# A four-layer graph network on eight cores: the turns of four engines and the PSUM banks are put in another order

**Trace summary.** How to read it: one execution, slowest core, us unless ns; L and a number is a source line. 1 busy time by engine, 2 the same in 40 slices (tenths; PEclk the granted TensorE clock), 3 DMA queues, 4 the chain that set the end, 5 groups by cost and what they waited for, 6 DMA issues and landing times.

```text
span 124.2 us, 2602 instructions; the slowest of 8 cores (119.9 to 124.2 us)
## 1 busy us (share of the span) xinstructions
PE 114.5 (92%) x838; PEld 107.4 (87%) x838; DVE 88.5 (71%) x251; ACT 73.2 (59%) x197; POOL 51.9 (42%) x109
## 2 busy tenths in 40 slices
...
DMA packets 3497, 3.09 MB, mean 25 GB/s; under 512 B 507, under 2 KB 3100, under 8 KB 3484
## 3 DMA queue, kind: packets, MB, share of 16 engines
...
...
## 4 chain that ended last, share of the span: by engine, by line
PE 72%; issue 6%; DVE 6%; ACT 5%; DMA 4%; POOL 4%; SPq 1%; ACTq 0%; POOLq 0%; DVEq 0%
PE psum L714 14%; PE psum L727 11%; PE psum L721 7%; PE psum L732 7%; PE psum L733 6%; PE psum L737 6%; PE psum L707 6%; PE psum L875 5%; PE psum L747 5%; DMA adj_tr<-adj_t 4%; PE psum L919 2%; POOL y L339 1%; PE psum L812 1%; ACT scores L652 1%; DVE state L461 1%
## 5 line engine op out<-in xcount | busy, mean ns | idle before, releaser
L346 POOL TENSOR_TENSOR state_lo<-state,state_hi 128x256 fp32r<-128x256 f32 x20 | 15.2, 762 | 32.7 <-ACT state_hi L619 32.7
L732 PE MATMUL psum<-m_hi,gate_hi 128*128 128x256 f32 x60 | 18.9, 316 | 0.7 <-ACT r_gate L632 0.6
L733 PE MATMUL psum<-m_hi,gate_lo 128*128 128x256 f32 x60 | 16.7, 280 | 0.0
L737 PE MATMUL psum<-m_lo,gate_hi 128*128 128x256 f32 x60 | 16.5, 286 | 0.0
L732 PEld LDWEIGHTS psum<-m_hi,gate_hi 128*128 128x128 f32 x60 | 11.3, 189 | 1.3 <-ACT r_gate L632 0.8
L875 PE MATMUL psum<-rh,gate_u 128*128 128x256 f32 x40 | 12.3, 388 | 0.0
L627 ACT ACTIVATE m_hi<-psum 128x256 fp32r<-128x256 f32 x20 | 7.5, 382 | 7.3 <-PE psum L721 7.2
L733 PEld LDWEIGHTS psum<-m_hi,gate_lo 128*128 128x128 f32 x60 | 11.4, 189 | 0.1
L443 DVE SCALAR_TENSOR_TENSOR rh<-r_gate,state 128x256 f32<-128x256 f32 x20 | 9.2, 461 | 3.1 <-ACT r_gate L632 2.9
L449 DVE SCALAR_TENSOR_TENSOR kept<-z_gate,state 128x256 f32<-128x256 f32 x20 | 9.5, 474 | 2.7 <-ACT z_gate L636 2.6
L324 POOL TENSOR_TENSOR rstd<-var_eps,minus_half 128x2 f32<-128x2 f32 x16 | 11.1, 695 | 0.4
...
## 6 DMA issues: line engine op xcount, KB each, us to landing
...
```

The costliest lines, as they stand in the source:

```text
L346: pool.tensor_tensor(state_lo[g], state[g], state_hi[g].bitcast(F32), ALU.subtract).then_inc(state_lo_set, 1)
L732: pe.matmul(out, gate_hi[:, which, :], v_hi, start=start, stop=False, skip_group_check=True)
L733: return pe.matmul(out, gate_lo[:, which, :], v_hi, start=False, stop=False, skip_group_check=True)
L737: return pe.matmul(out, gate_hi[:, which, :], v_lo, start=False, stop=False, skip_group_check=True)
```

**Starting point.**

| | us |
|---|---|
| median of 3 runs | 123.79 |
| lowest, highest | 123.58, 124.75 |
| the profiled execution's own time | 125.95 |
| its span, core 5, the slowest | 124.2 |
| spans of the other cores | 119.9 to 122.7 |
| TensorE busy on core 5 | 114.5 (92%) |
| VectorE, ScalarE, GpSimd busy | 88.5, 73.2, 51.9 |

**Task.**

```python
h = jnp.maximum(_layernorm(x, axis=-1), 0.0)
x = x + _L0_gnn_ref(h, adj, adj, Theta1, bias)          # Chebyshev hops of order 2, relu
h = jnp.maximum(_layernorm(x, axis=-1), 0.0)
x = x + _L1_gnn_ref(h, adj, adj, ..., 5)                # gated unit, 5 steps
h = jnp.maximum(_layernorm(x, axis=-1), 0.0)
x = x + _L2_gnn_ref(h, a, adj, adj)                     # attention, norm over all scores
h = jnp.maximum(_layernorm(x, axis=-1), 0.0)
x = x + _L3_gnn_ref(h, adj, adj, weight_1)              # hops adj h, adj^2 h, adj^3 h

def step(h, _):                                         # of layer 1
    m_in = jnp.einsum('nm,bmd->bnd', in_matrix, h)
    m_out = jnp.einsum('nm,bmd->bnd', out_matrix, h)
    av = jnp.concatenate([m_in, m_out], axis=-1)
    u3 = h @ u3_w.T + u3_b
    z = jax.nn.sigmoid(av @ w3_w.T + w3_b + u3)
    r = jax.nn.sigmoid(av @ w4_w.T + w4_b + u3)
    hv = jnp.tanh(av @ w5_w.T + w5_b + (r * h @ u5_w.T + u5_b))
    h = (1.0 - z) * h + z * hv
    return (h, None)
```

**Change tried.** Every operation stays, with the same operands. The four lists VECTOR, SCALAR, TENSOR and POOL are put in another order, and the TensorE turns take other banks. Of what moves, these are the parts spoken of below:
- start: norm0:0 stands ahead of adj_lo on VectorE, turn0:0 ahead of power0 on TensorE, h0_hi:0 ahead of bias_hi on ScalarE; `warm`, one small Exp, moves from the head of ScalarE's list to a place behind state_hi:1.2
- between the layers: power2 stands between w4_low:3.3 and w34:3.3 (before: ahead of w4_low:3.3); more turns stand ahead of turn2:2 and turn3:0; on GpSimd the norms of layers 2 and 3 go ahead of x2_half
- w5 and w34 change places in many steps

The diff, cut; the old list of VectorE, one long line that begins with `stats0:0 adj_lo norm0:0 adj_t_lo bias_lo h0_lo:0`, is left out:

```diff
 VECTOR = """
...
+    stats0:0 norm0:0 adj_lo adj_t_lo stats0:1 h0_lo:0 bias_lo norm0:1 stats0:2 stats0:3 power0_lo h0_lo:1 power1_lo
+    norm0:2 norm0:3 h0_lo:2 x1:0 stats1:0 x1:1 norm1:0 stats1:1 ht_lo:0.0 gate_lo norm1:1 h0_lo:3 m_lo:0.0 x1:2
...
+    nbias_t1:0 rh:2.4 m_lo:3.3 x2:1 top_t0:0 stats2:1 kept:2.4 lift:2.4 nbias_t0:0 state:2.4 inv_t1:0 rh:3.3
+    values_t1:0 inv_t0:0 x2:2 values_t0:0 stats2:2 kept:3.3 lift:3.3 state:3.3 power2_lo spread:1 square:1 ht_lo:3.4
+    variance:1 x3:0 stats3:0 shift:1 m_lo:3.4 scores_t0:1 scores_t1:1 leaky_t0:1 rh:3.4 spread:2 leaky_t1:1 top_t0:1
+    square:2 kept:3.4 lift:3.4 nbias_t0:1 state:3.4 h3_lo:0 variance:2 top_t1:1 x2:3 nbias_t1:1 stats2:3 inv_t0:1
...
"""
 SCALAR = """
-    warm adj_hi adj_t_hi bias_hi h0_hi:0 h0_turned:0 power0_hi hops0_a:0 h0_hi:1 h0_hi:2 power1_hi hops0_b:0
-    h0_turned:1 hops0_b:1 gate_hi h0_turned:2 hops0_a:1 hops0_a:2 h0_hi:3 hops0_b:2 h1_hi:0 state0:0 state_hi:0.0
...
-    m_hi:2.4 z_gate:1.4 state_hi:3.3 cand:1.4 ht_hi:3.3 r_gate:2.4 m_hi:3.3 z_gate:2.4 cand:2.4 power2_hi r_gate:3.3
-    weights_t0:0 weights_t1:0 z_gate:3.3 cand:3.3 h2:1 state_hi:3.4 ht_hi:3.4 tanh:0 m_hi:3.4 r_gate:3.4 h2:2
...
+    adj_hi adj_t_hi h0_hi:0 bias_hi h0_turned:0 hops0_a:0 h0_hi:1 power0_hi h0_turned:1 power1_hi hops0_b:0 h0_hi:2
+    hops0_a:1 hops0_b:1 h0_turned:3 gate_hi h0_turned:2 hops0_a:2 h1_hi:0 hops0_b:2 state0:0 state_hi:0.0 h0_hi:3
...
+    m_hi:0.2 ht_hi:2.1 state_hi:2.1 r_gate:0.2 r_gate:1.1 m_hi:2.1 h1_hi:3 state0:3 z_gate:0.2 cand:0.2 state_hi:3.0
+    r_gate:2.1 z_gate:1.1 cand:1.1 ht_hi:0.3 state_hi:0.3 m_hi:3.0 z_gate:2.1 cand:2.1 m_hi:0.3 state_hi:1.2 warm
+    ht_hi:1.2 r_gate:0.3 r_gate:3.0 state_hi:2.2 m_hi:1.2 ht_hi:2.2 z_gate:0.3 cand:0.3 r_gate:1.2 z_gate:3.0
...
+    state_hi:2.4 r_gate:1.4 m_hi:2.4 z_gate:1.4 ht_hi:3.3 cand:1.4 state_hi:3.3 r_gate:2.4 m_hi:3.3 weights_t1:0
+    z_gate:2.4 cand:2.4 r_gate:3.3 weights_t0:0 power2_hi z_gate:3.3 cand:3.3 h2:1 tanh:0 state_hi:3.4 ht_hi:3.4
+    m_hi:3.4 h2:2 r_gate:3.4 z_gate:3.4 cand:3.4 h3_hi:0 h3_turned:0 weights_t0:1 weights_t1:1 hop_a:0 hop_c:0
...
"""
 TENSOR = """
-    wake@0 power0@1 turn0:0@2 power0_rest hop0_a:0@3 hop0_a_low:0 out0:0@4 power1@5 hop0_b:0@6 turn0:1@7 hop0_a:1@0
-    hop0_b:1@2 out0_hops:0 turn0:2@3 hop0_a:2@1 hop0_a_low:1 out0:1@6 hop0_a_low:2 out0_hops:1 hop0_b:2@7 out0:2@5
-    hop0_a:3@2 turn1:0@4 adj:0.0@3 out0_hops:2 adj_low:0.0 turn0:3@0 hop0_b:3@1 u3:0.0@6 w4:0.0 w4_low:0.0 w5:0.0@7
...
-    adj_low:3.3 w34:2.4 back:1@3 u5:2.4 w4:3.3 power2@0 w4_low:3.3 w5:3.3@1 w34:3.3 back:2@7 u5:3.3 turn2:1@2
-    attend_t0:0@5 column:1@3 turn:3.4@4 attend_t1:0 row:1@0 var:1@7 adj:3.4@6 adj_low:3.4 u3:3.4@1 w4:3.4 w4_low:3.4
-    w5:3.4@2 turn2:2@3 w34:3.4 u5:3.4 column:2@5 turn3:0@4 hop3_a:0@7 back:3@6 var:2@0 attend_t0:1@3 row:2@1 out3:0@2
-    hop3_c:0@5 attend_t1:1 hop3_a_low:0 hop3_b:0@4 out3_a:0 turn2:3@6 out3_b:0 out3_c:0 column:3@0 row:3@5 var:3@1
...
+    wake@0 turn0:0@5 power0@4 hop0_a:0@2 power0_rest hop0_a_low:0 power1@3 turn0:1@0 hop0_a:1@5 out0:0@2 hop0_b:0@1
+    hop0_b:1@7 hop0_a_low:1 out0_hops:0 turn0:3@4 out0:1@6 out0_hops:1 turn0:2@3 hop0_a:2@5 hop0_a_low:2 hop0_b:2@0
+    turn1:0@7 out0:2@3 adj:0.0@6 adj_low:0.0 out0_hops:2 turn1:1@2 u3:0.0@1 w4:0.0 w4_low:0.0 hop0_a:3@6
...
+    adj_low:3.3 w5:2.4@1 w34:2.4 back:1@3 u3:3.3@5 u5:2.4 w4:3.3 w4_low:3.3 power2@4 w34:3.3 back:2@0 w5:3.3@6
+    u5:3.3 turn2:1@1 attend_t0:0@2 attend_t1:0 column:1@0 turn:3.4@7 var:1@2 adj:3.4@4 adj_low:3.4 turn2:2@5 row:1@2
+    u3:3.4@7 w4:3.4 w4_low:3.4 column:2@6 w5:3.4@1 w34:3.4 u5:3.4 row:2@3 turn3:0@0 var:2@6 back:3@2 hop3_a:0@7
+    hop3_a_low:0 hop3_c:0@2 attend_t0:1@0 attend_t1:1 hop3_b:0@2 turn2:3@5 out3:0@6 out3_a:0 column:3@2 out3_b:0
...
"""
 POOL = """
-    pick var_eps0:0 rstd0:0 cheb0 var_eps0:1 var_eps0:2 rstd0:1 rstd0:2 gate_sums var_eps0:3 weights3 rstd0:3
-    var_eps1:0 rstd1:0 var_eps1:1 rstd1:1 state_lo:0.0 var_eps1:2 rstd1:2 state_lo:1.0 state_lo:0.1 state_lo:2.0
+    pick var_eps0:0 rstd0:0 var_eps0:1 rstd0:1 cheb0 var_eps0:2 var_eps0:3 rstd0:2 rstd0:3 gate_sums var_eps1:0
+    rstd1:0 var_eps1:1 rstd1:1 state_lo:0.0 var_eps1:2 rstd1:2 state_lo:1.0 weights3 state_lo:0.1 state_lo:2.0
     state_lo:1.1 state_lo:0.2 var_eps1:3 rstd1:3 state_lo:2.1 state_lo:3.0 state_lo:0.3 state_lo:1.2 state_lo:2.2
-    state_lo:0.4 state_lo:3.1 state_lo:1.3 state_lo:2.3 x2_half:0 var_eps2:0 minus_mean2:0 rstd2:0 norm2:0
-    state_lo:3.2 state_lo:1.4 rs:0 state_lo:2.4 state_lo:3.3 x2_half:1 var_eps2:1 minus_mean2:1 rstd2:1 norm2:1
-    x2_half:2 state_lo:3.4 minus_mean2:2 var_eps2:2 rs:1 rstd2:2 norm2:2 var_eps3:0 minus_mean3:0 rstd3:0 norm3:0 rs:2
-    x2_half:3 var_eps2:3 minus_mean2:3 rstd2:3 norm2:3 var_eps3:1 minus_mean3:1 rstd3:1 norm3:1 rs:3 var_eps3:2
-    minus_mean3:2 rstd3:2 norm3:2 var_eps3:3 minus_mean3:3 rstd3:3 norm3:3
+    state_lo:0.4 state_lo:3.1 state_lo:1.3 state_lo:2.3 var_eps2:0 rstd2:0 minus_mean2:0 norm2:0 state_lo:3.2
+    state_lo:1.4 rs:0 state_lo:2.4 x2_half:0 state_lo:3.3 var_eps2:1 rstd2:1 minus_mean2:1 norm2:1 var_eps2:2
+    rstd2:2 minus_mean2:2 norm2:2 state_lo:3.4 rs:1 minus_mean3:0 x2_half:1 var_eps3:0 rstd3:0 norm3:0 rs:2
+    var_eps2:3 rstd2:3 minus_mean2:3 norm2:3 var_eps3:1 rstd3:1 minus_mean3:1 norm3:1 rs:3 x2_half:3 x2_half:2
+    var_eps3:2 minus_mean3:2 rstd3:2 norm3:2 var_eps3:3 rstd3:3 minus_mean3:3 norm3:3
 """
```

More of the change, by code:

```diff
@@ L45 @@
 VECTOR = """
-    stats0:0 adj_lo norm0:0 adj_t_lo bias_lo h0_lo:0 stats0:1 stats0:2 stats0:3 power0_lo norm0:1 norm0:2 h0_lo:1 h0_lo:2 power1_lo x1:0 gate_lo stats1:0 norm0:3 x1:1 norm1:0 stats1:1 h0_lo:3 ht_lo:0.0 x1:2 norm1:1 m_lo:0.0 stats1:2 ht_lo:1.0 rh:0.0 norm1:2 kept:0.0 lift:0.0 ht_lo:2.0 state:0.0 m_lo:1.0 ht_lo:0.1 rh:1.0 m_lo:2.0 m_lo:0.1 kept:1.0 lift:1.0 rh:0.1 state:1.0 kept:0.1 rh:2.0 lift:0.1 x1:3 state:0.1 ht_lo:1.1 stats1:3 kept:2.0 ht_lo:0.2 lift:2.0 m_lo:1.1 state:2.0 m_lo:0.2 norm1:3 ht_lo:2.1 rh:0.2 ht_lo:3.0 rh:1.1 kept:0.2 m_lo:2.1 lift:0.2 kept:1.1 state:0.2 lift:1.1 rh:2.1 state:1.1 m_lo:3.0 kept:2.1 ht_lo:0.3 lift:2.1 ht_lo:1.2 state:2.1 m_lo:0.3 rh:3.0 rh:0.3 ht_lo:2.2 kept:0.3 lift:0.3 kept:3.0 state:0.3 m_lo:1.2 m_lo:2.2 lift:3.0 ht_lo:0.4 rh:1.2 state:3.0 rh:2.2 kept:1.2 m_lo:0.4 lift:1.2 ht_lo:3.1 state:1.2 kept:2.2 rh:0.4 lift:2.2 state:2.2 kept:0.4 m_lo:3.1 lift:0.4 ht_lo:1.3 state:0.4 ht_lo:2.3 rh:3.1 x2:0 m_lo:1.3 stats2:0 kept:3.1 lift:3.1 m_lo:2.3 state:3.1 rh:1.3 rh:2.3 kept:1.3 ht_lo:3.2 lift:1.3 state:1.3 kept:2.3 m_lo:3.2 spread:0 square:0 lift:2.3 ht_lo:1.4 state:2.3 rh:3.2 variance:0 m_lo:1.4 ht_lo:2.4 shift:0 kept:3.2 lift:3.2 scores_t0:0 rh:1.4 state:3.2 m_lo:2.4 kept:1.4 leaky_t0:0 scores_t1:0 lift:1.4 ht_lo:3.3 state:1.4 rh:2.4 top_t0:0 leaky_t1:0 m_lo:3.3 x2:1 kept:2.4 stats2:1 lift:2.4 nbias_t0:0 top_t1:0 state:2.4 nbias_t1:0 rh:3.3 power2_lo inv_t0:0 x2:2 values_t0:0 kept:3.3 lift:3.3 inv_t1:0 state:3.3 values_t1:0 stats2:2 spread:1 square:1 ht_lo:3.4 variance:1 x3:0 stats3:0 shift:1 m_lo:3.4 scores_t1:1 scores_t0:1 leaky_t1:1 rh:3.4 leaky_t0:1 top_t1:1 top_t0:1 kept:3.4 nbias_t0:1 lift:3.4 nbias_t1:1 state:3.4 spread:2 inv_t0:1 square:2 values_t0:1 h3_lo:0 x2:3 variance:2 stats2:3 inv_t1:1 values_t1:1 shift:2 scores_t0:2 scores_t1:2 leaky_t0:2 x3:1 top_t0:2 stats3:1 nbias_t0:2 leaky_t1:2 top_t1:2 result:0 nbias_t1:2 spread:3 inv_t0:2 square:3 values_t0:2 inv_t1:2 variance:3 values_t1:2 h3_lo:1 shift:3 scores_t0:3 scores_t1:3 leaky_t0:3 x3:2 top_t0:3 leaky_t1:3 nbias_t0:3 stats3:2 top_t1:3 inv_t0:3 nbias_t1:3 values_t0:3 inv_t1:3 values_t1:3 result:1 h3_lo:2 x3:3 stats3:3 h3_lo:3 result:2 result:3
@@ new lines @@
+    stats0:0 norm0:0 adj_lo adj_t_lo stats0:1 h0_lo:0 bias_lo norm0:1 stats0:2 stats0:3 power0_lo h0_lo:1 power1_lo
+    norm0:2 norm0:3 h0_lo:2 x1:0 stats1:0 x1:1 norm1:0 stats1:1 ht_lo:0.0 gate_lo norm1:1 h0_lo:3 m_lo:0.0 x1:2
+    stats1:2 ht_lo:1.0 rh:0.0 norm1:2 kept:0.0 lift:0.0 state:0.0 ht_lo:2.0 m_lo:1.0 ht_lo:0.1 rh:1.0 m_lo:0.1
+    m_lo:2.0 kept:1.0 rh:0.1 lift:1.0 state:1.0 rh:2.0 kept:0.1 lift:0.1 state:0.1 kept:2.0 lift:2.0 ht_lo:1.1
+    state:2.0 ht_lo:0.2 x1:3 stats1:3 m_lo:1.1 m_lo:0.2 ht_lo:2.1 norm1:3 rh:0.2 rh:1.1 m_lo:2.1 ht_lo:3.0 kept:0.2
@@ new lines @@
+    lift:0.2 state:0.2 rh:2.1 kept:1.1 lift:1.1 ht_lo:0.3 state:1.1 m_lo:3.0 kept:2.1 m_lo:0.3 lift:2.1 ht_lo:1.2
+    state:2.1 rh:0.3 rh:3.0 m_lo:1.2 ht_lo:2.2 kept:0.3 lift:0.3 state:0.3 rh:1.2 m_lo:2.2 kept:3.0 lift:3.0
+    ht_lo:0.4 state:3.0 rh:2.2 kept:1.2 lift:1.2 m_lo:0.4 ht_lo:3.1 state:1.2 kept:2.2 rh:0.4 lift:2.2 m_lo:3.1
+    state:2.2 ht_lo:1.3 kept:0.4 lift:0.4 state:0.4 rh:3.1 ht_lo:2.3 x2:0 m_lo:1.3 stats2:0 kept:3.1 lift:3.1
+    m_lo:2.3 state:3.1 rh:1.3 rh:2.3 ht_lo:3.2 kept:1.3 lift:1.3 state:1.3 kept:2.3 lift:2.3 m_lo:3.2 state:2.3
@@ new lines @@
+    spread:0 ht_lo:1.4 square:0 rh:3.2 variance:0 ht_lo:2.4 m_lo:1.4 shift:0 kept:3.2 scores_t0:0 lift:3.2
```

(49 more changed lines are left out.)

21 lines of the change are left out of this document (18 added, 3 removed).

**Estimate beforehand.** TensorE was taken to bound the kernel, busy for 114.5 of 124.2 us. The sum was 123.8 - 1.6 (waits and start) - 0.3 (clock) + 0.4 (table load) + 0.6 (new waits) = 122.9 us, range 120.8 to 125.6 us.

**Effect.** The edit saved 4.2% of the run time.

| | before | after |
|---|---|---|
| median, us | 124.27 | 119.06 |
| lowest, highest | 123.58, 125.01 | 118.90, 119.34 |
| span of the slowest core in the profile | 124.2 (core 5) | 117.2 (core 4) |
| span of the fastest core in the profile | 119.9 | 115.2 |

The ratio is 0.958, 95% interval 0.950 to 0.967: faster by 4.2%, 5.2 us by the medians. The forecast was 122.9 us with a range that ended at 120.8 us. The direction was right; the gain was nearly six times the forecast one (0.9 us, from 123.8 to 122.9).

A forecast was written before the change was run, and what follows sets the result against it.

The forecast's parts named there:

- the term for the waits: Between 84 and 97 us TensorE waits 1.9 us for GpSimd's norms and 0.6 us for r_gate; 1.2 us expected back.
- the term for the clock: Granted clock is low from 12 to 18 and 90 to 100 us; shorter holes return some, counted as 0.3 us.
- the two charges: Time added: 0.4 us for warm's table load delaying the start, 0.6 us for new waits in the dense stretch.
- the start: Ahead of the first product of the adjacencies, norm0:0 and turn0:0 fill part of TensorE's hole: 0.4 us won.

**Why the forecast had the direction right and the size wrong.**

The forecast was 123.8 us less 1.6 us for shorter waits, less 0.3 us for the clock, plus 0.4 us for a later table load, plus 0.6 us for new waits in the dense stretch: 122.9 us. The kernel took 119.06 us against 124.27 us before.

**The main cause.** 4.1 us of the 5.2 us come from the last third of the kernel, where the gated unit of graph 3 ends and the attention and last layers begin. There TensorE takes 30.1 us instead of 34.2 us on the way from w4:3.3 (at about 79 us) to the last layer norm's transpose, turn3:3. With the new order in this part alone the kernel took 121.36 us where the kernel before took 126.02 us. The mechanism is the place of GpSimd's norms relative to what the other engines deliver. Before, GpSimd stood idle for 1.60 us in front of state_lo:3.4 and did norm2:2, the layer 2 norm of graph 2, only behind it. After, norm2:2 goes first, because VectorE has its moments ready earlier: stats2:2 starts 3.4 us behind w4:3.3 instead of 6.2 us (core 5). So the next norm that TensorE needs, norm3:0, starts 9.7 us behind w4:3.3 instead of 12.3 us.

Both sides are needed. With GpSimd's old order of the last third put back in the kernel after, the moments are as early, but norm2:2 waits behind state_lo:3.4 again: TensorE waits 3.4 us for norms instead of 0.7 us, and the kernel took 124.44 us against 124.75 us of the kernel before. With GpSimd's new list alone in the kernel before, the moments come late, state_lo:3.4 is held, and TensorE takes 14.8 us instead of 13.8 us from w4:3.3 to the first transpose of layer 3. That kernel took 127.38 us against 126.02 us, an interval of 0.2% faster to 2.4% slower, and it lost its time ahead of the last third (1.9 us), where its list was new too; over the last third it took 33.7 us, nearly the 34.2 us of before. So the gain is in the fit of GpSimd's order to that of the other three engines. Which of those three lists it needs was not tested.

**Right: where.** The forecast placed the gain at the two ends, named the waits for norms and for r_gate, and read that the dense stretch of the gated unit (adj:0.0 to w4:3.3) could move little. It moved by 0.4 us (58.3 to 57.9). The wait of 0.6 us for r_gate is gone.

**Wrong: the term for the waits.** This is the step that failed most: it gave 1.2 us back between 84 and 97 us, half of the 2.5 us that the list of waits shows. From w4:3.3 to turn3:0, the stretch of these waits, it was 2.7 us. Two things were missed. The list of TensorE's waits names only the last releaser at each stop; the idle time of GpSimd ahead of state_lo:3.4, which lay behind them, stood in GpSimd's own rows. And stalls that leave TensorE "busy", because matmuls overlap, are not in the list of waits at all: in the dense rows a matmul lasts 0.28 us and the next starts 0.12 us behind it, so a short delay between two leaves no idle time. Up to its last matmul TensorE was idle for 5.4 us on core 4 before (117.2 - 111.8 busy) and for 4.8 us on core 1 after (112.4 - 107.6 busy), with 838 matmul records in both, so that most of what went was booked as busy time, lost clock included.

**Wrong: the term for the clock.** It counted 0.3 us and called the rest bound to when data land. That holds at most for the dip at the start. It also priced the later dip at 1.0 us from the window from 90 to 100 us of core 5 alone; there the clock was 0.93 from 100 to 110 us too, so the dip was 1.7 us as on the other cores. This dip, a granted clock of 0.83 on seven of eight cores, was brought on by TensorE's own idle places just before it: with four matmuls on zeros put into them the clock is 1.00 on all cores, and the way through the last layers takes 19.4 us instead of 20.3 us, though the kernel does more work. In the kernel after it is 19.0 us. So the clock was worth 1.0 us, and it comes with the shorter waits, not beside them. The Trainium skill says in "TensorE: Matmul & The Clock Gate", Part 1, that the engine's clock is 1.2 GHz when it is idle and that activity releases it. The run with the filled waits agrees that activity keeps the clock. But it fell here though TensorE was busy for 8.5 to 9.0 us of the 10 us from 80 to 90 us and its longest stops were 1.0 to 1.3 us, so idle time must not be read as one long pause.

**Wrong: the two charges.** `warm` leaves the head of ScalarE's list, and its table load was feared to run behind the wait for adj; it was charged with 0.4 us, half of a delay of 0.8 us. It starts at 0.73 us in both kernels, so there was no charge. New waits in the dense stretch were charged with 0.6 us; that stretch became 0.4 us shorter. Together the charges took 1.0 us off a gain that was there. The size of the first was worked out from rows, its weight was a guess; the second was read from no row and was caution put into the sum where it belonged into the range.

**Partly right: the start.** 0.4 us were forecast. Between the first product of the adjacencies (power0) and the first step of the gated unit (adj:0.0) the fastest core wins 0.7 us (13.7 to 13.0), the median over the cores 0.2 us. New order up to w4:3.3 alone gave 123.47 us against 126.02 us, with a wide interval (0.6% to 3.5%). I then held that the new start spares one core a long stretch of low clock. The new order for the first 20 us only gave 124.71 us against 124.75 us, and one core had such a stretch again: the theory fell. How the gain ahead of w4:3.3 is made up stays open.

**The sum again.** The medians of the stretches give 2.7 + 1.4 + 0.4 + 0.2 = 4.7 us where 0.9 us was forecast. Of the 3.8 us between them 1.5 us are the waits, 1.1 us the last layers with their clock, 1.0 us the two charges and 0.4 us the dense stretch, less 0.2 us at the start. The other 0.5 us of the 5.2 us was not traced to a stretch.

**The range** ended at 120.8 us, 1.7 us too high. It was drawn around a sum in which the parts were taken as independent. They were not: behind w4:3.3 the norms, the waits of TensorE and the clock stand and fall together. In the kernel after with GpSimd's old order put back there, that part takes 33.8 to 35.2 us instead of 30.1 us.
